# Moving the expert adds and the next tokens' normalisation within VectorE's order of an attention unit

## The chip, the core and the metric

The kernel runs on one core of one Trainium2 chip. A core has TensorE (PE, matmuls; PEld are its weight loads), VectorE (DVE), ScalarE (ACT), GpSimd (POOL) and SyncE (SP, which here only starts transfers). Each runs its own list of instructions in order and waits on semaphores for the others. The metric is the time of one execution on the device, in microseconds (us). Before the change it is 2947.99 us, the median of 3 runs (2947.88 to 2950.78).

## The reference, cut to what matters

Two layers: a state-space block and a mixture of experts, then cross attention and a quantised feed-forward, each on a layer-normalised `x` and added back to it. What the change touches is where the second half of the experts' result is added and normalised, and the attention that consumes it:

```python
# experts: each token's 8 expert rows, weighted, are added to the token
out = jnp.zeros_like(x).at[tok].add(y * w[:, None])

def _layernorm(x, axis=-1, eps=1e-05):
    m = jnp.mean(x, axis=axis, keepdims=True)
    v = jnp.var(x, axis=axis, keepdims=True)
    return (x - m) / jnp.sqrt(v + eps)

# attention: 4 batch entries of 512 tokens, 16 heads of 128
q = rmsnorm((hidden_states @ Wq).reshape(B, Sq, H, D), gq)
scores = jnp.einsum('bqhd,bkhd->bhqk', q, k) * scale
attn = jax.nn.softmax(scores, axis=-1)
out = jnp.einsum('bhqk,bkhd->bqhd', attn, v)
return out.reshape(B, Sq, H * D) @ Wo
```

## The kernel before, in words

The stages follow one another: state space, routing and dispatch, experts, attention, feed-forward. The change is inside the function `attention`, which takes 64 units: 4 batch entries times 16 heads, in the order of `pp` (8 groups) and `k` (8 units each); unit number u = 8 pp + k, and its number within a batch entry is u mod 16. Everything is written out, with no loop on the chip.

Products are made from high and low parts in fp32r, so each needs three matmuls, and each tile needs a high part (a copy, by ScalarE) and a low part (a subtraction, by VectorE out of PSUM, by GpSimd for keys and values). A unit is, on TensorE: scores of query tiles 0 and 1 (`ps_s`, two banks), the previous unit's product with the values (`ps_o`), scores 2 and 3, the next unit's queries (`ps_q`), transposes of probabilities 0 and 1 (`ps_p`), a tile of the output product (`ps_yo`), sums of squares of the queries (`ps_b`), transposes 2 and 3. Between them VectorE takes maxima (`high`) and turns them into the exponent's bias (`neg`, L2132), ScalarE takes the exponential (`prob`, L1942) with its sum, VectorE inverts the sum (`rden`, L2140), GpSimd multiplies by it (L2036). VectorE's `q_ms` (L2114) starts GpSimd's root `q_rs` (L2030), which the next unit's `neg` needs.

Beside this the same units finish the expert layer for the next batch entry. Its 512 tokens are 4 tiles of 128, each with 8 expert rows, 32 pieces in all. `gather(pp, k, i)` on GpSimd starts an indirect DMA that brings piece 3 (u mod 16) + i into a ring of 4 rows (`got_row`), and `gather_add(u, i)` on VectorE (L2167) multiplies it by its weight and adds it to `X`. Three pieces go into a unit, so units 0 to 10 of batch entries 0 to 2 carry them. When a tile has all 8 pieces, `token_stats` takes mean and variance (units `STATS`), one unit later GpSimd takes the root and VectorE `nbias`, and one further unit later the normalised tile `a_xn_row` is made, transposed by TensorE into `ps_yo` and split into `x_t`. `ended_stats` takes statistics of the batch entry that attention has finished, in units 4 to 8 and 10 of the next one.

The order is by hand, in the function `unit` of each engine. GpSimd's is: `k_t_low` of the next unit, gather 0, two normalisations, `v_s_low` of the next unit, gather 1, a token's root, two normalisations, `q_rs`, gather 2.

Of the kernel before, what the change touches and what calls it, by code (L numbers as in the profile page):

```python
# [9 lines left out]
ALU = mybir.AluOpType  # L10
ACT = mybir.ActivationFunctionType
# [56 lines left out]
def wait(eng, sem, value):  # L68

    if not isinstance(value, int) or value > 0:  # L70
        eng.wait_ge(sem, value)
# [1578 lines left out]
def attention(nc, c, m, d):  # L1650


    with ExitStack() as ctx:
# [3 lines left out]
        U = 2 * HG  # L1657
# [20 lines left out]
        xn = p.sb("a_xn_row", [P, DM])  # L1678
# [3 lines left out]
        t_rooted, t_biased, t_normed = p.sem("t_rooted"), p.sem("t_biased"), p.sem("t_normed")  # L1682
# [29 lines left out]
                for k in range(U):  # L1712
                    unit(eng, pp, k)

        STATS = (3, 5, 8, 11)

        def arriving(u, i):

# [5 lines left out]
        def token_tile(u, lag):  # L1724

            b, k = u // NH, u % NH - lag
            if b + 1 >= BATCH or k not in STATS:
                return None
            return b * ST + STATS.index(k), (b + 1) * ST + STATS.index(k)

# [183 lines left out]
        def _(act):  # L1914
# [45 lines left out]
            def before(pp, k):  # L1960
                return (pp, k - 1) if k else (pp - 1, U - 1)

            def token_norm(pp, k):
                tok = token_tile(pp * U + k, 2)
                if tok:
                    n, t = tok
                    act.wait_ge(t_biased, n + 1)
                    wait(act, t_turned, n)
                    act.activation(xn[:, :], c.X[:, t, :], ACT.Identity, scale=c.rstd[:, t:t + 1],
                                   bias=c.nbias[:, t:t + 1]).then_inc(t_normed, 1)  # L1970

            def token_part(pp, k):
                tok = token_tile(pp * U + k, 2)
                if tok:
# [13 lines left out]
            def unit(act, pp, k):  # L1988
                nxt, more = ((pp, k + 1) if k + 1 < U else (pp + 1, 0)), not is_last(pp, k)
                if more:  # L1990
                    k_part(*nxt)
                token_norm(pp, k)
                exponent(pp, k, 0)
                exponent(pp, k, 1)
                if not is_first(pp, k):
                    out_part(*before(pp, k))
                token_part(pp, k)
                if more:
                    v_part(*nxt)
                exponent(pp, k, 2)  # L2000
                exponent(pp, k, 3)
                if more:
                    q_part(*nxt)
                for qt in range(ST):
                    turned(pp, k, qt)
# [98 lines left out]
        def _(dve):  # L2104
# [56 lines left out]
            def gather_add(u, i):  # L2161
                piece = arriving(u, i)
                if piece:
                    g, t, kk = piece
                    dve.wait_ge(arrived[g % RING], 16 * (g // RING + 1))
                    wait(dve, added, g)
                    dve.scalar_tensor_tensor(out=c.X[:, t, :], in0=got[:, g % RING, :],  # L2167
                                             scalar=m.weight[:, t, kk:kk + 1], in1=c.X[:, t, :],
                                             op0=ALU.mult, op1=ALU.add).then_inc(added, 1)
# [35 lines left out]
            def token_norm(pp, k):  # L2205
                tok = token_tile(pp * U + k, 1)
                if tok:
                    n, t = tok
                    dve.wait_ge(t_rooted, n + 1)
                    dve.scalar_tensor_tensor(out=c.nbias[:, t:t + 1], in0=bn2[:, 0:1], scalar=-1.0,  # L2210
                                             in1=c.rstd[:, t:t + 1], op0=ALU.mult, op1=ALU.mult).then_inc(t_biased, 1)

            def token_part(pp, k):
                tok = token_tile(pp * U + k, 2)
                if tok:
                    n, t = tok
                    low(x_part(t, 1), ps_y[:, :].rearrange("p (k l) -> p k l", k=KD), x_part(t, 0), t_high, n + 1, t_low)
# [41 lines left out]

            def unit(dve, pp, k):  # L2260
                nxt, more = ((pp, k + 1) if k + 1 < U else (pp + 1, 0)), not is_last(pp, k)
                u = pp * U + k
                maxima(pp, k, 0)
                if u:
                    gather_add(u - 1, 1)
                reciprocals(pp, k, 0)
                if not is_first(pp, k):
                    out_part(*before(pp, k))
                token_part(pp, k)
                maxima(pp, k, 1)  # L2270
                if u:
                    gather_add(u - 1, 2)
                reciprocals(pp, k, 1)
                if more:
                    q_part(*nxt)
                turned(pp, k, 0)
                turned(pp, k, 1)
                gather_add(u, 0)
                if k >= HG:
                    add(pp, 0, k - HG)  # L2280
                elif pp:
                    add(pp - 1, 1, k)
                if more:
                    q_mean_part(*nxt)
                turned(pp, k, 2)
                turned(pp, k, 3)
                token_stats(pp, k)
                token_norm(pp, k)
                ended_stats(pp, k)
# [326 lines left out]
```

## Time and profile before

The profiled execution took 2947.99 us; the span from its first to its last instruction is 2946.6 us.

| | busy, us | share of the span |
|---|---|---|
| PE | 2458.6 | 83% |
| PEld | 1739.2 | 59% |
| DVE | 1898.2 | 64% |
| ACT | 1265.7 | 43% |
| POOL | 1540.6 | 52% |

In the profile L2132 is line 2132 of the kernel, an instruction is written out<-in, and x256 says how many there are. A timeline's row has the start, the duration, the engine, line and operation, and in brackets how long the engine had been idle before it and what ended that. Starts are in us from the span's start. Attention runs from about 1834 to 2772 us. A share of busy time is a mean over stages with different limits, so what the change is worth has to be read in this stage alone.

### The profile page before, as it was taken

To read this page: it belongs to the slowest core of one execution; us is meant where nothing else is said; L and a number is where in the kernel's file an instruction comes from. 1 tells how busy PE (TensorE), PEld (TensorE's weight loads), DVE (VectorE), ACT (ScalarE), POOL (GpSimd) and SP (SyncE) were. 2 spreads that over 40 slices of the span, in tenths; PEclk is the share of its full clock that TensorE was granted. 3 is DMA by queue.
4 is the path that set the end of the run, shared out by engine and by line. 5 is a ranking of instruction groups with operands and counts; after the bars stand their busy time and mean duration, and the time that the engine had idled before them with its cause. 6 is when DMAs were issued, how large, how long until landed. Compare 5 with 4: busy or idle time off the path is not lost. (4 is left out here: it accounts for less than half of the span.)

```text
span 2946.6 us, 42001 instructions
## 1 busy us (share of the span) xinstructions
PE 2458.6 (83%) x11156; PEld 1739.2 (59%) x11174; DVE 1898.2 (64%) x3134; ACT 1265.7 (43%) x2486; POOL 1540.6 (52%) x1262
## 2 busy tenths in 40 slices
PE   5868776577426889999999992999999999999797
PEld 1323332266315667777777771778777777877553
DVE  5999999967104634674444445776776676556586
ACT  3565554242204633332222221555555555555375
POOL 1656555533570066667666626764664665444122
PEclk7989898978757989999999995999999999999999
DMA  4979797635453399998788745543543453333101
GB/s 167 294 249 297 251 291 252 228 143 207 188 219 126 126 324 343 305 336 288 252 258 265 263 141 182 161 155 113 184 148 117 148 174 122 101 128 101 58 1 58
DMA packets 271499, 572.07 MB, mean 194 GB/s; under 512 B 26993, under 2 KB 92657, under 8 KB 270593
## 3 DMA queue, kind: packets, MB, share of 16 engines
q1 hardware_dynamic: 218080, 381.54, 39.0%
q0 software_dynamic: 44032, 167.80, 17.1%
q10 hardware_dynamic: 9248, 21.11, 2.1%
q8 instruction: 60, 0.98, 0.1%
q14 instruction: 79, 0.64, 0.1%
HBM read 361.69 MB, written 208.67 MB: 194 GB/s over the span
## 5 line engine op out<-in xcount | busy, mean ns | idle before, releaser
L555 POOL TENSOR_TENSOR b_u<-du,bc 128x1024 f32<-128x1024 f32 x128 | 301.2, 2353 | 238.6 <-DVE c_state L626 117.2
L409 PE MATMUL ps_y<-c_state,ident 128*128 128x512 f32 x512 | 278.5, 672 | 154.2 <-DVE c_state L626 154.2
L1942 ACT ACTIVATE prob<-ps_s,neg,q_rs 128x512 f32<-128x512 f32 x256 | 197.1, 774 | 265.8 <-DVE neg L2132 265.8
L617 DVE TENSOR_TENSOR_SCAN state<-ps_decay,b_u 128x1024 f32<-128x1024 f32 x128 | 292.5, 2285 | 11.0
L1459 PE MATMUL ps_o<-w_dn,hid_t 96*128 x632 | 297.5, 593 | 0.0
L409 PEld LDWEIGHTS ps_y<-c_state,ident 128*128 128x128 f32 x512 | 96.1, 205 | 320.5 <-DVE c_state L626 239.1
L1495 ACT ACTIVATE silu_g<-ps_gu 128x192 f32<-128x192 f32 x159 | 52.6, 331 | 532.4 <-PE ps_gu L1440 527.4
L2036 POOL TENSOR_SCALAR prob<-prob,rden 128x512 f32<-128x512 f32 x256 | 175.6, 695 | 199.9 <-DVE rden L2140 199.9
L471 ACT ACTIVATE ps_decay<-delta,a_neg 128x511 f32<-128x511 f32 x256 | 166.0, 681 | 226.0 <-DVE state L617 225.4
L1440 PE MATMUL ps_gu<-w_gu_high,rows_t_high 128*128 (+1 forms) x636 | 228.4, 359 | 11.4 <-POOL w_gu_low L1325 8.5
L1325 POOL TENSOR_TENSOR w_gu_low<-raw_gu,w_gu_high 128x1536 fp32r<-128x1536 f32 x64 | 223.5, 3492 | 11.7 <-POOL w_gu_high L1323 11.7
L1581 DVE TENSOR_TENSOR hid<-silu_g,ps_gu 128x192 f32<-128x192 f32 x159 | 56.3, 354 | 247.0 <-ACT silu_g L1495 246.9
L1440 PE MATMUL ps_gu<-w_gu_high,rows_t_low 128*128 (+1 forms) x636 | 215.0, 338 | 0.0
L1440 PE MATMUL ps_gu<-w_gu_low,rows_t_high 128*128 (+1 forms) x636 | 214.5, 337 | 0.0
L1916 ACT ACTIVATE prob_t_high<-ps_p 128x512 fp32r<-128x512 f32 x256 | 140.6, 606 | 129.3 <-PE ps_p L1830 129.3
L98 POOL DMA_INDIRECT rows_dram<-xn,pos_row x128 | 127.2, 994 | 129.2 <-DVE pos_row L1013 66.2
L2108 DVE TENSOR_TENSOR prob_t_low<-ps_p,prob_t_high 128x512 fp32r<-128x512 f32 x256 | 164.3, 684 | 40.2 <-ACT prob_t_high L1916 39.7
L1787 PE MATMUL ps_q<-x_t,w_q 128*128 128x512 f32 x768 | 188.7, 395 | 1.5 <-DVE x_t L2108 1.5
L1140 PE MATMUL ps_kk<-kv_w,kv_ctx 128*128 x384 | 100.5, 422 | 101.5 <-ACT kv_k L1175 51.5
L626 DVE TENSOR_TENSOR c_state<-state,bc 128x1024 f32<-128x1024 f32 x128 | 176.4, 1379 | 0.0
L1787 PEld LDWEIGHTS ps_q<-x_t,w_q 128*128 128x128 f32 x768 | 146.4, 191 | 33.6 <-issue 1.9
L2124 DVE TENSOR_REDUCE high<-ps_s 128x1 f32<-128x512 f32 x256 | 163.6, 680 | 2.2 <-PE ps_s L1787 2.0
(336 smaller groups left out, 5978.5 us busy)
## 6 DMA issues: line engine op xcount, KB each, us to landing
bc<-bc_dram SPq DMA_DIRECT2D x128, 512.0 KB, 6.0
raw_gu<-in_gate_up POOLq DMA_DIRECT2D x64, 768.0 KB, 5.9
rows<-rows_dram SPq DMA_DIRECT2D x160, 256.0 KB, 4.7
y_dram<-y SPq DMA_DIRECT2D x158, 256.0 KB, 4.5
rows_dram<-zeros SPq DMA_DIRECT2D x46, 768.0 KB
w_q<-wq_dram SPq DMA_DIRECT2D x64, 512.0 KB, 3.6
w_o<-wo_dram SPq DMA_DIRECT2D x16, 2048.0 KB, 10.1
w_dn<-in_down POOLq DMA_DIRECT2D x64, 384.0 KB, 6.4
```

Of the source, the lines that this page charges most:

```text
L409: mm = pe.matmul(ps_y[e][:, :], c.ident[:, :], c_state[:, q % 2, g, :], start=False, stop=False)
L471: e = act.activation(decay[q % 2][:, g * SEQ + 1:(g + 1) * SEQ], slot(delta, n)[:, 1:], ACT.Exp, scale=a_neg[:, i:i + 1])
L555: pool.tensor_tensor(out=b_u[:, q % 2, :, :], in0=slot(du, n).rearrange("p (a l) -> p a l", a=1).broadcast_to([P, G, SEQ]), in1=bc[:, g % ...
L617: dve.tensor_tensor_scan(state[:, q % 2, :], decay[q % 2][:, :], b_u[:, q % 2, :, :].rearrange("p g l -> p (g l)"), 0.0, ALU.mult, ALU.add ...
L626: dve.tensor_tensor(out=c_state[:, q % 2, :, :], in0=state[:, q % 2, :].rearrange("p (g l) -> p g l", g=G), in1=bc[:, g % BR, 1, :, :], op ...
L1325: pool.tensor_tensor(out=flat(w_gu[1]), in0=raw_gu[slot][:, :], in1=flat(w_gu[0]), op=ALU.subtract).then_inc(gu_ready, 1)
L1440: mm = pe.matmul(ps_gu[par][:, :], rows_t[par][x][:, k, :], w_gu[w][:, ds1(slot), k, :].rearrange("p a f -> p (a f)"), start=n == 0, stop= ...
L1459: mm = pe.matmul(ps_o[par][:, :], hid_t[par][:, k, :], w_dn[:, ds1(slot), k, :].rearrange("p a f -> p (a f)"), start=k == 0, stop=k == 1)
L1787: mm = pe.matmul(out, lhs[a], rhs[b], start=i == 0, stop=i == n - 1)
L1942: act.activation(prob[:, qt, :], ps_s[qt % 2][:, :], ACT.Exp, scale=q_rs[:, k % 2, qt:qt + 1], bias=neg[:, qt:qt + 1], accum_out=den[:, qt ...
L2036: pool.tensor_scalar(out=prob[:, qt, :], in0=prob[:, qt, :], scalar1=rden[:, qt:qt + 1], scalar2=1.0, op0=ALU.mult, op1=ALU.mult).then_inc ...
L2108: dve.tensor_tensor(out=out, in0=ps, in1=hi, op=ALU.subtract).then_inc(sem, 1)
```

## The change

VectorE's order in a unit changes in three places, and one piece of work changes its engine. `gather_add` of piece 1 was done in the following unit, behind its first `neg`; it is now done in its own unit, between the third and fourth low parts. Piece 2 was added behind the second `neg` of the following unit; it is now added ahead of the second maxima there. Piece 0 was added behind the second low part, now ahead of it. The normalisation of a token tile, on ScalarE two units after the statistics, is now on VectorE one unit after them, directly behind `nbias`. Since piece 1 is in `X` one unit earlier, the statistics of tile 0 stand in unit 2 instead of 3 and those of tile 3 in unit 10 instead of 11.

```diff
-        STATS = (3, 5, 8, 11)
+        STATS = (2, 5, 8, 10)
...
-            def token_norm(pp, k):
-                tok = token_tile(pp * U + k, 2)
-                if tok:
-                    n, t = tok
-                    act.wait_ge(t_biased, n + 1)
-                    wait(act, t_turned, n)
-                    act.activation(xn[:, :], c.X[:, t, :], ACT.Identity, scale=c.rstd[:, t:t + 1],
-                                   bias=c.nbias[:, t:t + 1]).then_inc(t_normed, 1)
...
-                token_norm(pp, k)
                 exponent(pp, k, 0)
...
                                              in1=c.rstd[:, t:t + 1], op0=ALU.mult, op1=ALU.mult).then_inc(t_biased, 1)
+                    dve.wait_ge(t_biased, n + 1)
+                    wait(dve, t_turned, n)
+                    dve.tensor_scalar(out=xn[:, :], in0=c.X[:, t, :], scalar1=c.rstd[:, t:t + 1],
+                                      scalar2=c.nbias[:, t:t + 1], op0=ALU.mult, op1=ALU.add).then_inc(t_normed, 1)
...
-                u = pp * U + k
                 maxima(pp, k, 0)
-                if u:
-                    gather_add(u - 1, 1)
                 reciprocals(pp, k, 0)
                 if not is_first(pp, k):
                     out_part(*before(pp, k))
                 token_part(pp, k)
+                if pp * U + k:
+                    gather_add(pp * U + k - 1, 2)
                 maxima(pp, k, 1)
-                if u:
-                    gather_add(u - 1, 2)
                 reciprocals(pp, k, 1)
                 if more:
                     q_part(*nxt)
                 turned(pp, k, 0)
+                gather_add(pp * U + k, 0)
                 turned(pp, k, 1)
-                gather_add(u, 0)
...
                 turned(pp, k, 2)
+                gather_add(pp * U + k, 1)
                 turned(pp, k, 3)
                 token_stats(pp, k)
                 token_norm(pp, k)
```

VectorE's order in unit 2, from its first `neg` to `q_ms`, before. `X<-got_row` is an expert add, `prob_t_low` are the low parts of the probabilities, and the maxima are TENSOR_REDUCE:

```order
L2132 TENSOR_TENSOR neg<-high,q_rs 128x2
L2167 SCALAR_TENSOR_TENSOR X<-got_row,weight,X 128x512
L2140 RECIPROCAL rden<-a_den 128x2
L2108 TENSOR_TENSOR o_t_low<-ps_o,o_t_high 128x512
L2124 TENSOR_REDUCE high<-ps_s 128x1 x2
L2132 TENSOR_TENSOR neg<-high,q_rs 128x2
L2167 SCALAR_TENSOR_TENSOR X<-got_row,weight,X 128x512
L2140 RECIPROCAL rden<-a_den 128x2
L2108 TENSOR_TENSOR q_t_low<-ps_q,q_t_high 128x512
L2108 TENSOR_TENSOR prob_t_low<-ps_p,prob_t_high 128x4x128 x2
L2167 SCALAR_TENSOR_TENSOR X<-got_row,weight,X 128x512
L2114 TENSOR_SCALAR q_ms<-ps_b 128x4
```

The same unit after, from `o_t_low` to the fourth low part's place (line numbers are about ten lower):

```order
L2098 TENSOR_TENSOR o_t_low<-ps_o,o_t_high 128x512
L2157 SCALAR_TENSOR_TENSOR X<-got_row,weight,X 128x512
L2114 TENSOR_REDUCE high<-ps_s 128x1 x2
L2122 TENSOR_TENSOR neg<-high,q_rs 128x2
L2130 RECIPROCAL rden<-a_den 128x2
L2098 TENSOR_TENSOR q_t_low<-ps_q,q_t_high 128x512
L2098 TENSOR_TENSOR prob_t_low<-ps_p,prob_t_high 128x4x128
L2157 SCALAR_TENSOR_TENSOR X<-got_row,weight,X 128x512
L2098 TENSOR_TENSOR prob_t_low<-ps_p,prob_t_high 128x4x128
L2104 TENSOR_SCALAR q_ms<-ps_b 128x4
L2098 TENSOR_TENSOR prob_t_low<-ps_p,prob_t_high 128x4x128
L2157 SCALAR_TENSOR_TENSOR X<-got_row,weight,X 128x512
```

The adds behind the two `neg` are gone from there; one stands ahead of the second maxima, one between the first two low parts, one between the last two.

The end of a VectorE unit with a token's normalisation, after; before, `nbias` was followed by the maxima at once:

```order
L2098 TENSOR_TENSOR prob_t_low<-ps_p,prob_t_high 128x4x128
L2157 SCALAR_TENSOR_TENSOR X<-got_row,weight,X 128x512
L2098 TENSOR_TENSOR prob_t_low<-ps_p,prob_t_high 128x4x128
L2200 SCALAR_TENSOR_TENSOR nbias<-a_bn,rstd 128x1
L2204 TENSOR_SCALAR a_xn_row<-X,rstd,nbias 128x512
L2114 TENSOR_REDUCE high<-ps_s 128x1 x2
L2122 TENSOR_TENSOR neg<-high,q_rs 128x2
```

Two more instructions, an add and the normalisation, stand between the third low part and the next unit's maxima. GpSimd's own list keeps its order, apart from the tokens' roots, which come one unit earlier for tiles 0 and 3.

## Rows read from the trace of the kernel before

**Rows 1.** Windows: stretch and its length, then busy (x) of PE, PEld, DVE, ACT, POOL

```profile
2532.84:2588.91 56.07, 55.18 (x291) 45.92 (x290) 32.33 (x64) 31.73 (x69) 25.20 (x29) 1.00 0.36 113
2092.50:2106.99 14.49, 14.18 (x75) 11.32 (x74) 10.88 (x21) 7.82 (x18) 10.25 (x10) 1.00 0.40 126
```

**Rows 2.** Timeline of VectorE, from unit 18's first `neg` to unit 19's

```profile
2095.49 1.00 DVE L2132 TENSOR_TENSOR neg<-high,q_rs 128x2 f32<-128x2 f32 x1
2096.41 0.74 DVE L2167 SCALAR_TENSOR_TENSOR X<-got_row,weight,X 128x512 f32<-128x512 f32 x1
2098.19 0.17 DVE L2140 RECIPROCAL rden<-a_den 128x2 f32<-128x2 f32 x1 [1.04 <-ACT prob L1942]
2098.68 0.69 DVE L2108 TENSOR_TENSOR o_t_low<-ps_o,o_t_high 128x512 fp32r<-128x512 f32 x1 [0.32 <-ACT o_t_high L1916]
2099.28 1.28 DVE L2124 TENSOR_REDUCE high<-ps_s 128x1 f32<-128x512 f32 x2
2100.60 0.62 DVE L2132 TENSOR_TENSOR neg<-high,q_rs 128x2 f32<-128x2 f32 x1
...
2105.69 0.74 DVE L2167 SCALAR_TENSOR_TENSOR X<-got_row,weight,X 128x512 f32<-128x512 f32 x1
...
2106.95 0.15 DVE L2114 TENSOR_SCALAR q_ms<-ps_b 128x4 f32<-128x4 f32 x1
...
2108.67 1.28 DVE L2124 TENSOR_REDUCE high<-ps_s 128x1 f32<-128x512 f32 x2
2109.99 0.96 DVE L2132 TENSOR_TENSOR neg<-high,q_rs 128x2 f32<-128x2 f32 x1
```

**Rows 3.** Timeline of GpSimd and, in the last row, ScalarE, same stretch

```profile
2096.63 1.38 POOL L2044 DMA_INDIRECT got_row<-y_dram,pos_row  x1 [0.16 <-issue]
2098.57 1.37 POOL L2036 TENSOR_SCALAR prob<-prob,rden 128x512 f32<-128x512 f32 x2 [0.56 <-DVE rden L2140]
2099.92 1.28 POOL L2024 TENSOR_TENSOR v_s_low<-raw_v,v_s_high 128x512 fp32r<-128x512 f32 x1
...
2107.29 1.04 POOL L2030 TENSOR_TENSOR q_rs<-q_ms,power 128x4 f32<-128x4 f32 x1 [2.64 <-DVE q_ms L2114]
2108.53 1.06 POOL L2044 DMA_INDIRECT got_row<-y_dram,pos_row  x1 [0.20 <-ACT k_t_high L1916]
2109.61 1.30 POOL L2018 TENSOR_TENSOR k_t_low<-raw_k,k_t_high 128x512 fp32r<-128x512 f32 x1
...
2096.53 0.78 ACT L1942 ACTIVATE prob<-ps_s,neg,q_rs 128x512 f32<-128x512 f32 x1 [2.58 <-DVE neg L2132]
```

**Rows 4.** Groups by line in attention, 1830 to 2770 us

```profile
L2167 DVE SCALAR_TENSOR_TENSOR X<-got_row,weight,X 128x512 f32<-128x512 f32 x96 | 71.9, 749 | 0.2 <-DMA got_row<-y_dram,pos_row 0.2
```

**Rows 5.** Timeline of VectorE and GpSimd around unit 26's first `neg`

```profile
2214.16 1.91 DVE L2132 TENSOR_TENSOR neg<-high,q_rs 128x2 f32<-128x2 f32 x1
...
2213.73 1.04 POOL L2059 TENSOR_TENSOR rstd<-f_vare,power 128x4 f32<-128x4 f32 x1
2214.76 1.28 POOL L2018 TENSOR_TENSOR k_t_low<-raw_k,k_t_high 128x512 fp32r<-128x512 f32 x1
```

**Rows 6.** Timeline of VectorE and GpSimd in attention's prologue

```profile
1821.48 0.85 DVE L2238 SCALAR_TENSOR_TENSOR nbias<-f_bn,rstd 128x1 f32<-128x1 f32 x1
1822.37 1.46 DVE L2241 TENSOR_SCALAR prob<-X,rstd,nbias 128x512 f32<-128x512 f32 x1
...
1821.06 1.26 POOL L2018 TENSOR_TENSOR k_t_low<-raw_k,k_t_high 128x512 fp32r<-128x512 f32 x1
1822.29 1.25 POOL L2024 TENSOR_TENSOR v_s_low<-raw_v,v_s_high 128x512 fp32r<-128x512 f32 x1
```

**Rows 7.** Instructions of lines 2241, 2210, 2044: ns min/median/max; landings of line 2044

```profile
L2241 DVE TENSOR_SCALAR prob<-X,rstd,nbias x4: 546/547/1455, 1797.4 to 1822.4; 128x512 f32<-128x512 f32 x4
...
L2210 DVE SCALAR_TENSOR_TENSOR nbias<-a_bn,rstd x12: 150/150/1660, 1906.3 to 2491.6; 128x1 f32<-128x1 f32 x12
...
DMA to landing us min/median/max: 3.3/5.1/7.7
```

## The prediction, on record before the changed kernel ran

> **What bounds the kernel now.** The change touches only the attention stage, so I read that stage from the inside: the windows first, then the timeline of one unit, engine by engine, then what each engine waits for. The kernel works through 64 units (one head of one batch entry each), and a unit begins where TensorE starts the scores of its first query tile. Four units late in the stage, which add no expert rows, take 56.07 us, so 14.02 us each, with TensorE busy for 55.18 of it [rows 1]: that is TensorE's floor. Unit 18, the third of the second batch entry, which adds three expert rows, takes 14.49 us [rows 1]. TensorE has the same matmuls there, so something else sets the pace.
>
> The timeline of that unit shows what. Follow VectorE's first `neg` (minus the maximum times the scale) round to the next unit's. It ends at 2095.49 + 1.00 = 2096.49, and the next one at 2109.99 + 0.96 = 2110.95 [rows 2]: 14.46 us, the unit's own length. Backwards from 2110.95: `neg` should take 0.16 us and took 0.96, and it ended 0.04 us after GpSimd's `k_t_low` (2109.61 + 1.30 = 2110.91 [rows 3]). That subtraction started when GpSimd was done with a gather's DMA (2108.53 + 1.06), which followed `q_rs` (2107.29 + 1.04), which waited for VectorE's `q_ms`, ending at 2107.10 [rows 2, 3]. And `q_ms` stands at the end of VectorE's and ScalarE's own chain, which began with the second `neg`, ended at 2101.22. So the loop is first `neg`, ScalarE's two exponentials, `o_t_low`, the maxima of the second half, second `neg`, its exponentials, `q_t_low`, two low parts, one add of an expert row, `q_ms`, then GpSimd's root, gather and `k_t_low`. Whatever is put on it is paid in full; TensorE's floor lies 0.47 us below this unit's length.
>
> Now the three adds of a unit. The one of piece 1 starts right behind the first `neg` (2096.41 [rows 2]); behind it VectorE still sat idle for 1.04 us until ScalarE had the exponentials done (row of `rden`). So it costs nothing. The one of piece 2 stands in the same kind of hole behind the second `neg`. Only piece 0, at 2105.69, is on the loop.
>
> **The change part by part.**
>
> *Piece 2, moved ahead of the second maxima.* It leaves a free hole and comes between `o_t_low` and the maxima, on the loop. VectorE would reach it at 2099.28, where the maxima start now [rows 2]. An add takes 0.749 us [rows 4], 0.74 in this unit. But GpSimd is then in the second of its two normalisations (2098.57 + 1.37 = 2099.94, the second from about 2099.26) and goes on without a gap to `v_s_low` (2099.92 to 2101.20 [rows 3]). Both read SBUF, and the add reads two SBUF operands, as `neg` does. That such VectorE instructions stand still while GpSimd's run is in the rows: both `neg` of this unit ended 0.02 to 0.04 us after a GpSimd subtraction [rows 2, 3], and the added normalisation's twin in the prologue took 1.46 us beside one, against 0.55 us for the same form alone [rows 6, 7]. No row has an expert add beside a normalisation, so I bound it:
> - not held at all: the add runs 2099.28 to 2100.02, the maxima (1.28, started 0.08 early as all of them are) to 2101.22, second `neg` to 2101.42: 0.20 us later than now, since `v_s_low` holds it to 2101.22 anyway.
> - held until the normalisation ends, and served before `v_s_low`: add 2099.94 to 2100.68, maxima to 2101.88, `v_s_low` pushed to 2100.68 to 2101.96, `neg` done at about 2102.02: 0.80 us later.
> - held through `v_s_low` too: add 2101.20 to 2101.94, maxima to 2103.14, `neg` to 2103.34: 2.12 us later.
>
> Does a waiting VectorE instruction get in between two GpSimd ones? The rows say both. A `neg` that waited from 2214.16 was passed over at the end of `rstd` (2214.77) and ended at 2216.07, 0.03 us after the `k_t_low` behind it [rows 5]. An `nbias` that waited from 1821.48 ended at 1822.33, just as `k_t_low` gave way to `v_s_low`, and then the normalisation behind it was held by `v_s_low` [rows 6]. The second pair is two long GpSimd instructions, as here, so I take 0.80 and keep both ends.
>
> The Trainium skill, "SBUF — State Buffer", section "Who interferes with whom", says that a VectorE instruction with two SBUF inputs and a GpSimd instruction that reads SBUF exclude one another, and that the second one to issue blocks until the first finishes. By that rule the add, which asks before `v_s_low`, is served in between, 0.80 us; the first `neg` of [rows 5] does not agree with it, the `nbias` of [rows 6] does.
>
> *Piece 1, moved to the unit's end, between the third and fourth low part.* With 0.80 us on everything, `q_ms` ends at 2107.90, `q_rs` runs 2108.09 to 2109.13. VectorE's third low part (0.69 us, as `o_t_low` [rows 2]) starts at 2107.82, so the add asks at 2108.42, while the root runs. If the root holds it, as [rows 5] show for a root and a `neg`, it runs 2109.13 to 2109.87. The gather's DMA starts at 2109.33; beside an add such an instruction ends 0.86 us after the add (2096.63 + 1.38 against 2096.41 + 0.74 [rows 2, 3]), so at 2110.73 and not 2110.39: 0.34 us more for `k_t_low` and the next first `neg`. VectorE's own path (fourth low part to 2110.47, maxima to 2111.67) is just covered by that, `k_t_low` ending at 2112.05. Bounds: 0 if the root does not hold the add, 0.34 if it does; I take 0.34.
>
> *Piece 0, one place forward.* The same instructions stand before `q_ms` as before, and GpSimd is idle there: 0.
>
> So 0.80 + 0.34 = 1.14 us per unit that carries piece 2. There are 96 adds [rows 4], 32 for each of three batch entries, three to a unit, so ten such units each: 30 x 1.14 = 34 us.
>
> *The tail of VectorE's unit.* Token statistics and the norm follow the fourth low part. Now VectorE's maxima end at 2109.95 by [rows 2] and `neg` only at 2110.95, so about 0.8 us of tail is covered. After, 2111.67 against 2112.09, 0.2 us is. That is some 0.6 us of lost cover for each of 12 statistics (7 us) and, a little less, for the eight tails with statistics of finished tokens between the batches (4 us). The normalisation leaves ScalarE's place ahead of the first exponential; that frees nothing, since there ScalarE waits 2.58 us for `neg` [rows 3]. On VectorE it adds 0.55 us [rows 7] to twelve tails, about 0.4 of it beyond the cover, 5 us; if `k_t_low` holds it, 1.46 as in [rows 6]. Against that, `nbias`, 0.15 us, now sometimes waits up to 1.66 us [rows 7] and moves to another place: minus 2 to 3 us. Sum 14.
>
> *Arrivals.* Piece 2's DMA is issued at 2108.53, 7.1 us before its add now, about 5.6 to 6 us after the change. Landings take 3.3 to 7.7 us, 5.1 in the middle [rows 7]: a few units wait up to a microsecond or more, 2 us in all. Token tiles finished one unit sooner (units 2 and 10 of 16) give nothing: the next batch's queries are wanted only at unit 15.
>
> Sum: 34 + 14 + 2 = 50 us. The profiled execution took 2947.99 us, its span 2946.6, and it is the median of the three runs, so 2998 us.
>
> **The rivals.**
> - *Passed over each time:* the add waits through `v_s_low`. 30 x (2.12 + 0.34) = 74, the tails 14, twelve normalisations held by `k_t_low` 9: 97, so 3045 us. For it: [rows 5]. Against: [rows 6].
> - *Hardly held:* normalisation and root do not block the add. 30 x 0.20 = 6, tails with 0.4 us less cover in some twenty units, 6: 2960 us. For it: no row shows a normalisation holding anything. Against: it reads SBUF as the subtractions do.
> - *Not slower:* the second `neg` waits for `v_s_low` already (0.62 us where 0.16 would do, [rows 2]), so an add in front of the maxima is paid by that wait. This decides if the maxima still end by 2101.2, which by the sum above misses by 0.06 to 0.20 us even where the add is not held; a start of the add a tenth earlier would do. Then only the `nbias` waits go, 3 us: 2945 us. Against: it also needs the last add and the norm hidden in the tail.
>
> **How the numbers follow.** Forecast (served between) 0.42, passed over 0.30, hardly held 0.16, not slower 0.12. A measurement of this kernel tells about 0.2% (5.9 us) from no change; of the last case two thirds lie within that, one third below. Faster 0.04, same 0.08, slower 0.88. The range 2957 to 3050 holds the forecast and the first two rivals and leaves out the last and what lies beyond.
>
> **What the profile after would show.** The loop from first `neg` to first `neg` in a plain gathering unit: 15.6 us if I am right, 16.9 if passed over, 14.7 if hardly held; the four late units stay at 14.02. The expert add before the maxima shows 1.4 us or so, or 2.6, or 0.74 at its shortest; the second add of the unit's end about 1.4 if the root holds it. TensorE waits longer before the third scores, for `prob`, and before the last transposes, for `prob_t_low`. Wrong would be a unit at 14.5 us with an unheld add, or stretches outside 1834 to 2475 us that change.

## The result

The changed kernel takes 3003.39 us (median of 4 runs, 2993.46 to 3008.31) against 2948.28 us (2947.88 to 2950.78) for the kernel before: a ratio of 1.0183, with an interval of 1.0167 to 1.0199. It is slower by about 55 us; 2998 us was forecast. Its profiled execution took 3005.93 us, of which the span is 3004.3 us. The page says of the engines, in order TensorE, its weight loads, VectorE, ScalarE, GpSimd:

```profile
PE 2476.1 (82%) x11156; PEld 1752.0 (58%) x11174; DVE 1905.5 (63%) x3146; ACT 1259.6 (42%) x2474; POOL 1534.1 (51%) x1262
```

The twelve normalisations have gone from ScalarE's count to VectorE's, and VectorE is busy for only 7.3 us more than before, while the span grew by 57.7. An instruction that is held counts as busy while it stands, so this sum hides changes that cancel in part: the adds, `nbias` and the normalisations come to 34.7 us more, the `neg` to 18.9 us less. Only the twelve normalisations, 0.55 us each, are work that VectorE did not have before; most of the added time is waiting. The yardstick used from here on is the length of attention, from the end of its first `neg` to the end of its last: 917.2 us before. In the changed kernel the `neg` line reads (shortest, median and longest in ns, first and last start):

```profile
L2122 DVE TENSOR_TENSOR neg<-high,q_rs x128: 160/161/952, 1842.1 to 2810.5; 128x2 f32<-128x2 f32 x128
```

That is 968.5 us, 51.3 us more. The other 6.4 us of the span lie outside attention, and over all the kernels profiled here that remainder moves between 2023 and 2036 us in no order that follows the edits, so they are not put down to the change. One execution was profiled of each kernel; how steady the yardstick is shows in the last batch entry, which gathers nothing: from the first `neg` of its first unit to that of its last it took 213.4 to 213.8 us in all of them but the last experiment's, which changes these units too (210.0).

The windows of the changed kernel, columns as in [rows 1]: the four late units, then units 18, 20 and 23:

```profile
2589.48:2645.54 56.06, 55.17 (x291) 45.91 (x290) 32.33 (x64) 31.73 (x69) 25.13 (x29) 1.00 0.36 114
2117.01:2132.15 15.14, 14.22 (x76) 11.32 (x74) 10.54 (x21) 7.94 (x17) 9.88 (x10) 1.00 0.38 121
2147.67:2166.01 18.34, 15.25 (x80) 11.80 (x78) 13.71 (x24) 8.42 (x18) 9.66 (x10) 1.00 0.59 208
2197.65:2216.79 19.14, 16.34 (x80) 12.99 (x78) 14.47 (x26) 8.32 (x18) 9.68 (x10) 0.91 0.35 99
```

The late units stand where they stood, at 14.02 us each [rows 1]. Unit 18 went from 14.49 [rows 1] to 15.14. Units 20 and 23, in the same batch entry, take 18.3 and 19.1. (The last three columns are TensorE's granted clock as a share of full speed, the DMA engines' share and GB/s. The 0.91 does not explain the length of unit 23: unit 39, the same one of the next batch entry, took 19.14 at 1.00.) (Here a stretch begins where TensorE starts a unit; in what follows a unit's loop is counted from the end of one first `neg` to the end of the next.) So there are two sizes of loss, and the timelines show one mechanism for each. VectorE from the end of unit 17 to unit 18's second `neg`, then GpSimd:

```profile
2117.66 0.75 DVE L2157 SCALAR_TENSOR_TENSOR X<-got_row,weight,X 128x512 f32<-128x512 f32 x1
...
2120.24 0.76 DVE L2122 TENSOR_TENSOR neg<-high,q_rs 128x2 f32<-128x2 f32 x1
...
2123.80 1.20 DVE L2157 SCALAR_TENSOR_TENSOR X<-got_row,weight,X 128x512 f32<-128x512 f32 x1
2124.91 1.28 DVE L2114 TENSOR_REDUCE high<-ps_s 128x1 f32<-128x512 f32 x2
2126.22 0.16 DVE L2122 TENSOR_TENSOR neg<-high,q_rs 128x2 f32<-128x2 f32 x1
...
2117.34 1.04 POOL L2020 TENSOR_TENSOR q_rs<-q_ms,power 128x4 f32<-128x4 f32 x1 [2.63 <-DVE q_ms L2104]
...
2123.08 1.37 POOL L2026 TENSOR_SCALAR prob<-prob,rden 128x512 f32<-128x512 f32 x2 [0.97 <-DVE rden L2130]
2124.42 1.72 POOL L2014 TENSOR_TENSOR v_s_low<-raw_v,v_s_high 128x512 fp32r<-128x512 f32 x1
```

Three things are to be seen. The add ahead of the maxima asked at 2123.80, was held until the normalisations ended at 2124.45, and ended 0.55 us later: 1.20 us instead of 0.75. `v_s_low` then gave way and took 1.72 us instead of 1.28 [rows 3]; the maxima went on beside it and the second `neg` was not held, so it ended at 2126.38, 5.38 us after the first, where before it was 4.73 [rows 2]. And the add at the end of unit 17 (2117.66) ran in 0.75 us, wholly beside the root `q_rs`, which did not hold it. Up to its second `neg` the unit pays 0.65 us, and a plain unit pays no more than that: unit 17's loop went from 14.47 to 15.12 us. (Unit 18 also has a tile's statistics in its tail now, 15.54.)

The large loss, from the tail of unit 19 into unit 20, VectorE first:

```profile
2149.58 2.05 DVE L2200 SCALAR_TENSOR_TENSOR nbias<-a_bn,rstd 128x1 f32<-128x1 f32 x1
2151.67 0.55 DVE L2204 TENSOR_SCALAR a_xn_row<-X,rstd,nbias 128x512 f32<-128x512 f32 x1
2153.45 0.16 DVE L2122 TENSOR_TENSOR neg<-high,q_rs 128x2 f32<-128x2 f32 x1
2156.41 0.68 DVE L2098 TENSOR_TENSOR x_t<-ps_yo,x_t 128x512 fp32r<-128x512 f32 x1
2157.01 1.85 DVE L2157 SCALAR_TENSOR_TENSOR X<-got_row,weight,X 128x512 f32<-128x512 f32 x1
2160.09 0.16 DVE L2122 TENSOR_TENSOR neg<-high,q_rs 128x2 f32<-128x2 f32 x1
...
2149.20 1.08 POOL L2034 DMA_INDIRECT got_row<-y_dram,pos_row  x1 [0.18 <-ACT k_t_high L1916]
2150.31 1.30 POOL L2008 TENSOR_TENSOR k_t_low<-raw_k,k_t_high 128x512 fp32r<-128x512 f32 x1
2155.69 1.36 POOL L2026 TENSOR_SCALAR prob<-prob,rden 128x512 f32<-128x512 f32 x2 [2.96 <-DVE rden L2130]
2157.03 1.28 POOL L2014 TENSOR_TENSOR v_s_low<-raw_v,v_s_high 128x512 fp32r<-128x512 f32 x1
```

`nbias` is one column and needs 0.15 us. It asked 0.38 us into a gather's DMA and was let go at 2151.63, when the `k_t_low` behind that DMA had ended at 2151.61: 2.05 us. The normalisation, the maxima and the first `neg` came behind it. Then the tile's `x_t` low part, 0.68 us of work, delayed the add until 2157.01. The probabilities' normalisations on GpSimd ended at 2157.05, but `v_s_low` went first and the add ended at 2158.86, 0.55 us after it: 1.85 us. This is the "passed over" case, and the second `neg` comes 6.64 us after the first, where in units with an `x_t` part it was 4.87 before. In all nine units with such a part and an add it is 6.63 to 6.66 us.

Over the stage (the changed kernel by line; shortest, median and longest in ns):

```profile
L2157 DVE SCALAR_TENSOR_TENSOR X<-got_row,weight,X x96: 740/745/1870, 1851.9 to 2517.4; 128x512 f32<-128x512 f32 x96
L2200 DVE SCALAR_TENSOR_TENSOR nbias<-a_bn,rstd x12: 151/1649/2072, 1901.7 to 2533.7; 128x1 f32<-128x1 f32 x12
```

The adds' mean went from 749 ns [rows 4] to 924, `nbias`'s median from 150 ns [rows 7] to 1649. Counted from one unit's start on TensorE to the next, 30.4 of the 51.3 us lie in nine units, the fifth, eighth and eleventh of each of the three gathering batch entries (4, 7 and 10 counted from 0). In those the `x_t` low part lies in front of the add, and the unit ahead ends with an `nbias`, which in six of the nine is held for 2 us. Most of the rest, some 19 us, lies in the 21 other units in which a piece 2 is added; the batch entry without gathers did not change. (The first gathering entry lost 18.0 us, the others 17.0 and 16.3. In its units 1 to 3 TensorE's granted clock was 0.82 to 0.88, against 1.00 in the kernel before.) Another cut tells the two places apart: from first to second `neg`, where piece 2 is, all units together pay 30.2 us, 16.4 of it in the nine, and behind the second `neg` they pay the other 21.1. TensorE's waits, of the kernel before and then after, in attention (total, times, longest):

```profile
PE ps_s L1787 <- ACT prob L1942: 13.0, 22, 2.0
PE ps_p L1830 <- DVE prob_t_low L2108: 2.0, 5, 0.5
```

```profile
PE ps_s L1787 <- ACT prob L1942: 20.3, 19, 2.2
PE ps_p L1830 <- DVE prob_t_low L2098: 19.3, 43, 0.6
```

So TensorE is late at the two places that the prediction named.

### The profile page after: what moved, and what is told of

Its sections match the earlier page's. It is cut to its first block and busy times, and to the rows that moved or that the text cites. A ratio compares the mean times of both kernels' runs of the same rounds, so it can differ in the third digit from the quotient of the medians.

```text
span 3004.3 us, 42000 instructions
## 1 busy us (share of the span) xinstructions
PE 2476.1 (82%) x11156; PEld 1752.0 (58%) x11174; DVE 1905.5 (63%) x3146; ACT 1259.6 (42%) x2474; POOL 1534.1 (51%) x1262
## 3 DMA queue, kind: packets, MB, share of 16 engines
q0 software_dynamic: 44032, 167.80, 16.7%
```

## The experiments

**One part at a time.** The first three each make one of the moves on the kernel before.

```diff
                 token_part(pp, k)
-                maxima(pp, k, 1)
                 if u:
                     gather_add(u - 1, 2)
+                maxima(pp, k, 1)
```

> Only piece 2's add is moved, from behind the second neg to ahead of the second maxima; everything else is the kernel before. Port theory (GpSimd's running instruction holds a VectorE instruction with two SBUF operands): 0.65 us in each of 21 plain gathering units, where the add is held for some 0.5 us by the normalisation, and about 1.8 us in the nine units with a token's x_t, where v_s_low gets in first: 14 + 16 = 30 us, so 2978 us; adds of about 1.2 and 1.85 us in the trace. Length theory (the add costs its 0.66 us on the loop and nothing holds it): 30 x 0.66 = 20 us, so 2968 us, adds of 0.74 us.

Measured: 2966.77 us against 2941.97, ratio 1.0085 (1.0063 to 1.0106); attention 938.9 us, +21.8. The time by itself is nearer to the length theory's 20 us than to the 30 of the port theory; the rows decide. The adds are not 0.74 us long there but 1.20 in unit 18 and 1.88 in unit 21, which has an `x_t` part. In unit 18 the loop went from 14.46 to 15.12 us, and first to second `neg` from 4.73 to 5.40, as in the changed kernel; in the nine units with an `x_t` part it went from 4.87 to between 6.46 and 6.66. Both of the prediction's cases occur in one kernel. Two more units (4 and 36) were passed over, 6.65 us: there the add had waited 0.8 and 0.9 us for its row to arrive. From first to second `neg` all this is 31.9 us; 10 of it come back later in the units, which is what the expectation left out.

```diff
                 maxima(pp, k, 0)
-                if u:
-                    gather_add(u - 1, 1)
                 reciprocals(pp, k, 0)
...
                 turned(pp, k, 2)
+                gather_add(u, 1)
                 turned(pp, k, 3)
```

> Only piece 1's add is moved, from behind the first neg to between the third and fourth low part. Port theory: the root does not hold it (0.74 us in the changed kernel's trace), the tail of a plain unit is covered for 1.0 us by q_rs, gather and k_t_low, so plain units stay at 14.5 us, and only tails with statistics or a held nbias lose cover: 5 to 12 us, so 2953 to 2960 us. Length theory: 0.66 us in each of 33 units, 22 us, so 2970 us. My prediction's step (the root holds it, 0.34 us each): 10 us plus the tails.

Measured: 2969.5 us, ratio 1.0085 (1.0056 to 1.0114); attention 941.2 us, +24.1. More than twice the 10 us that the sum gave this move, and more than the 5 to 12 expected of the port theory; the 22 us of the length theory are near. But length is not what the units show: unit 18's loop grew by 0.25 us, to 14.70, and unit 20's by 2.3, not each by 0.66. The rows around unit 18's first `neg` show that the root has no part in it:

```profile
2101.83 0.74 DVE L2167 SCALAR_TENSOR_TENSOR X<-got_row,weight,X 128x512 f32<-128x512 f32 x1
...
2104.41 0.48 DVE L2132 TENSOR_TENSOR neg<-high,q_rs 128x2 f32<-128x2 f32 x1
...
2101.94 1.58 POOL L2044 DMA_INDIRECT got_row<-y_dram,pos_row  x1 [0.19 <-issue]
2103.55 1.31 POOL L2018 TENSOR_TENSOR k_t_low<-raw_k,k_t_high 128x512 fp32r<-128x512 f32 x1
```

The add asked 0.08 us after the root's end and is unheld. It is the gather's DMA that takes 1.58 us beside it instead of 1.06 [rows 3], and `k_t_low` and `neg` come later with it. In the units with `nbias` the add makes VectorE reach it later, inside that DMA, and it is then held, 1.80 us in unit 20, whose loop took 16.82 us against 14.53. The twelve `nbias` took 16.7 us together, against 6.6 in the kernel before.

```diff
-                token_norm(pp, k)
                 exponent(pp, k, 0)
...
                                               in1=c.rstd[:, t:t + 1], op0=ALU.mult, op1=ALU.mult).then_inc(t_biased, 1)
+                    dve.tensor_scalar(out=xn[:, :], in0=c.X[:, t, :], scalar1=c.rstd[:, t:t + 1],
+                                      scalar2=c.nbias[:, t:t + 1], op0=ALU.mult, op1=ALU.add).then_inc(t_normed, 1)
```

> Only the normalisation is moved from ScalarE to VectorE behind nbias, with the old STATS and the old places of the adds. Port theory: nbias still starts at about 1.68 us of the unit, before k_t_low is at hand, so it and the normalisation run unheld (0.15 and 0.55 us) in units 7 and 10 of a batch entry, within the cover: 0 to 5 us, so 2948 to 2953 us. Rival (the normalisation itself is what makes the units with nbias 3 to 4 us longer in the changed kernel): nine such units and 25 us, so 2973 us.

Measured: 2965.99 us, ratio 1.0091 (1.0066 to 1.0116); attention 936.8 us, +19.7. My expectation of 0 to 5 us was wrong, and the rival's 25 us, by which the normalisation itself makes these units long, was near. At the end of unit 20, VectorE then GpSimd:

```profile
2138.16 0.15 DVE L2200 SCALAR_TENSOR_TENSOR nbias<-a_bn,rstd 128x1 f32<-128x1 f32 x1
2138.34 2.35 DVE L2204 TENSOR_SCALAR a_xn_row<-X,rstd,nbias 128x512 f32<-128x512 f32 x1
...
2137.98 1.09 POOL L2034 DMA_INDIRECT got_row<-y_dram,pos_row  x1 [0.19 <-ACT k_t_high L1916]
2139.09 1.31 POOL L2008 TENSOR_TENSOR k_t_low<-raw_k,k_t_high 128x512 fp32r<-128x512 f32 x1
```

`nbias`, asked 0.18 us into the DMA, was not held. The normalisation, asked 0.36 us into it, waited through the rest of the DMA and all of `k_t_low` and took 2.35 us instead of 0.55. So 0.18 us decide over 1.8 us. Seven of the twelve normalisations are held like this.

Some 4.5 of the 19.7 us, in three units, came at second hand, through TensorE's clock. In unit 37 of this run TensorE waited for the late exponentials, and then the product for the next queries took longer than in unit 36 (last row):

```profile
2384.43 0.50 PE L1787 MATMUL ps_s<-k_t_high,q_t_high 128*128 128x512 f32 x1 [2.07 <-ACT prob L1942]
2386.32 4.16 PE L1787 MATMUL ps_q<-x_t,w_q 128*128 128x512 f32 x12
...
2369.08 2.92 PE L1787 MATMUL ps_q<-x_t,w_q 128*128 128x512 f32 x12
```

The granted clock of the unit was 0.91, and its loop was 17.07 us, where unit 21, its twin in the batch entry before, had 1.00 and 15.47. Units 23 and 39 did the same after waits of 2.08 and 2.10 us; unit 21 had waited 2.06 us and kept its clock. So single units of a profiled run differ by 1.5 us for this reason, and the smaller steps below are to be read with that in mind.

The three moves alone give 21.8 + 24.1 + 19.7 = 65.6 us. The changed kernel, which has piece 0's move and the earlier statistics as well, has 51.3: the sum of parts is no measure of this change. That the parts share holds is tested below for one pair.

**Taking parts back out of the changed kernel.** Piece 2 goes back behind the second `neg`:

```diff
                 token_part(pp, k)
+                maxima(pp, k, 1)
                 if pp * U + k:
                     gather_add(pp * U + k - 1, 2)
-                maxima(pp, k, 1)
```

> The changed kernel with piece 2's add put back behind the second neg. Port theory: it gives back what piece 2 cost, 0.65 us in 21 units and 1.8 us in nine, 30 us: 3003 to 2973 us; nbias in units 4, 7 and 10 of a batch entry is still held for some 2 us, so these units stay near 16.5 us. Length theory: 20 us back, 2983 us.

Measured: 2983.71 us, ratio 1.0144 (1.0125 to 1.0164); attention 949.1 us, 19.4 less than the changed kernel, where the port theory had expected 30 us and the length theory 20. The adds' longest is 798 ns, so no add is held; `nbias` still has a median of 1236. From first to second `neg` it does give back 30 us, but 10.7 of them are lost again behind the second `neg`, as in the first experiment. Next, the normalisation goes back to ScalarE, `nbias` stays:

```diff
+                token_norm(pp, k)
                 exponent(pp, k, 0)
...
-                    dve.tensor_scalar(out=xn[:, :], in0=c.X[:, t, :], scalar1=c.rstd[:, t:t + 1],
-                                      scalar2=c.nbias[:, t:t + 1], op0=ALU.mult, op1=ALU.add).then_inc(t_normed, 1)
```

> The changed kernel with the normalisation back on ScalarE; nbias stays on VectorE at the tail. If the first VectorE instruction of the tail that needs the second path pays the hold, nbias still takes some 2.05 us and only the 0.55 us of the normalisation go: 7 us, attention 961 us. If the normalisation is what is held, 20 us go: attention 949 us.

Measured (a single run): 2986.82 us, attention 962.1 us, 6.4 less, about the length of twelve normalisations of 0.55 us. (One add, in unit 24, for whose row VectorE waited 0.4 us, was passed over in addition, so the match is not exact.) It is `nbias` that is held, median 1652 ns here too, so what is behind it matters little. Third, `nbias` and the normalisation both go ahead of the third low part, where GpSimd is between instructions:

```diff
                     q_mean_part(*nxt)
+                token_norm(pp, k)
                 turned(pp, k, 2)
...
                 token_stats(pp, k)
-                token_norm(pp, k)
                 ended_stats(pp, k)
```

> The changed kernel with nbias and the normalisation moved ahead of the third low part, so that they ask before GpSimd starts the gather's DMA. If what makes units with them 2 to 3 us longer is that they are held from within that DMA to the end of k_t_low, nbias takes 0.15 and the normalisation 0.55 us here, and each of twelve tails gives back about 1.5 us: attention 968.5 to some 950 us, 2985 us. If their length alone counts, nothing changes: 968 us, 3003 us.

Measured: 2983.9 us, ratio 1.0136 (1.0114 to 1.0158); attention 955.5 us, 12.9 less. Not quite the 950 expected, but of the size. The same work on the same engine, now neither held nor holding:

```profile
2130.01 0.15 DVE L2200 SCALAR_TENSOR_TENSOR nbias<-a_bn,rstd 128x1 f32<-128x1 f32 x1
2130.19 0.56 DVE L2204 TENSOR_SCALAR a_xn_row<-X,rstd,nbias 128x512 f32<-128x512 f32 x1
```

**Both taken out.** Piece 2 back behind the second `neg`, and `token_norm` early:

> The changed kernel with piece 2 back behind the second neg, and nbias and the normalisation ahead of the third low part: what is left is piece 1 at the unit's end and the work of the normalisation, unheld. Attention was 949.0 us with piece 2 alone put back and 955.5 with the normalisation alone moved forward, of 968.5. Hold theory: nearly all that is left above 917.2 is piece 1's lost cover, 0.2 to 0.6 us a unit, so 928 to 937 us. If the two relieve the same thing and overlap: 945 us or more.

Measured (a single run): 2960.05 us, attention 932.4 us. With this the 51.3 us fall into three steps, each between two runs: before to here +15.2 (piece 1 without its hole, an unheld normalisation on VectorE, and with them piece 0's place and the earlier statistics, which no run changes alone), here to the previous experiment +23.1 (piece 2), and on to the changed kernel +12.9 (the hold at the unit's end). They are one order of adding the parts; another would share them out differently, and each rests on one profiled execution at either end.

**Is it the second operand that is held?** The kernel of the first experiment, with a statistics instruction on the arrived row (one SBUF operand, 128x512) in the add's place. It leaves 30 of the rows out of `X`:

```diff
+                    if i == 2:
+                        dve.bn_stats(probe[:, g % 2, :], got[:, g % RING, :]).then_inc(added, 1)
+                        return
```

> As the run with only piece 2's add ahead of the second maxima, but piece 2 is not added: in its place stands a statistics instruction of nearly the same length (0.68 us) that reads one SBUF operand, so the 30 rows are left out of the sum. Measured from the first neg to the last, attention takes 917.2 us before and 938.9 with the add there. If GpSimd's instructions hold only VectorE instructions that need the second operand's path, this one runs at its own 0.68 us, v_s_low at 1.28, and the second neg comes 0.15 us later in plain units and 0.6 in the nine with x_t: attention 921 to 926 us. If length is what costs, 0.68 stands for 0.74 and attention stays at 937 us or more.

Measured (a single run): 2958.48 us, attention 927.4 us, +10.2, 1.4 above the upper end of the one expectation and 9.6 under the other. VectorE in unit 18, then GpSimd:

```profile
2101.04 0.68 DVE L2169 BATCH_NORM_STATS2 a_probe<-got_row 128x6 f32<-128x512 f32 x1
...
2102.95 0.16 DVE L2133 TENSOR_TENSOR neg<-high,q_rs 128x2 f32<-128x2 f32 x1
...
2100.33 1.37 POOL L2037 TENSOR_SCALAR prob<-prob,rden 128x512 f32<-128x512 f32 x2 [0.56 <-DVE rden L2141]
2101.68 1.28 POOL L2025 TENSOR_TENSOR v_s_low<-raw_v,v_s_high 128x512 fp32r<-128x512 f32 x1
```

At the same place, of nearly the same length, beside the same normalisation, it takes 0.68 us; over all 30 it was 0.682 to 0.696. First to second `neg` is 4.86 us, 0.13 more than with nothing there, because the second `neg`'s own wait for `v_s_low` (0.62 us, [rows 2]) pays for most of it. From first to second `neg` all units pay 14.0 us, where the adds cost 31.9, and 5.0 of it are waits of six statistics instructions for a row that had not arrived, which is why the length came out above the expectation. So most of what the move costs is the hold. The Trainium skill, "SBUF — State Buffer", section "Who interferes with whom", says that a VectorE instruction with at most one SBUF input does not contend with GpSimd outside the modes that use both ports, and that one with two does if GpSimd's instruction reads SBUF. Both rows agree with that. What the run does not separate: the statistics instruction also writes 6 columns where the add writes 512. `nbias`, with two operands, writes a single column and is held; the normalisation has one operand of 512 columns and is held too (2.35 us in the third experiment). Whether it runs in such a mode no run here shows, so the number of operands is not the whole account.

**Do the parts multiply?** The first and third experiments' edits together:

> Piece 2 ahead of the second maxima and the normalisation on VectorE together, piece 1 at its old place behind the first neg, old STATS. Alone they lengthened attention (first neg to last, 917.2 us before) by 21.8 and 19.7 us. Hold theory: with piece 2's 0.65 us the fourth low part follows q_ms without a pause, so nbias and the normalisation ask about 0.1 to 0.3 us ahead of the gather's DMA, are not held (0.15 and 0.55 us), and cost next to nothing: 939 to 945 us. Additive theory (each move has its price): 917.2 + 21.8 + 19.7 = 958.7 us.

Measured: 2981.94 us, ratio 1.0103 (1.0071 to 1.0134); attention 946.9 us, +29.7 where the two alone give 41.5. 1.9 us above the hold theory's range, 11.8 below the additive theory's 958.7. At the end of unit 20:

```profile
2155.93 0.15 DVE L2200 SCALAR_TENSOR_TENSOR nbias<-a_bn,rstd 128x1 f32<-128x1 f32 x1
2156.12 0.56 DVE L2204 TENSOR_SCALAR a_xn_row<-X,rstd,nbias 128x512 f32<-128x512 f32 x1
...
2156.22 1.09 POOL L2034 DMA_INDIRECT got_row<-y_dram,pos_row  x1 [0.19 <-issue]
```

Both ask before the DMA starts, and neither is held; only the first of the twelve normalisations is, 2.37 us, having asked 0.35 us into the DMA. The normalisation's price depends on when VectorE arrives.

**The other way: into the holes.** If VectorE's waits for the exponentials are free and the unit's end is not, then moving work out of the path should win. First piece 0 alone, from ahead of `q_ms` to the hole behind the second `rden`, on the kernel before:

```diff
                 reciprocals(pp, k, 1)
+                gather_add(u, 0)
...
                 turned(pp, k, 1)
-                gather_add(u, 0)
```

> The kernel before with only piece 0's add moved, from behind the second low part to between the second rden and q_t_low, where VectorE is idle for 0.81 us. It tells how much of the gain of the version with everything in idle stretches (attention 893.7 us against 917.2) comes from this one place. If the loop is as read, plain gathering units go from 14.46 to 14.02 us and the first ones without an output product from 13.87 to 13.2: some 12 to 15 us, attention 902 to 905 us. If GpSimd's normalisations, which the add now runs ahead of, become the bound: 914 us or more.

Measured (a single run): 2957.31 us against 2947.98, attention 919.7 us, +2.5 where 12 to 15 less were expected. A miss, and of the same kind as my forecast's. (6.7 us of the difference in time lie outside attention.) The plain units did what was expected, 14.46 to 14.03 us. But a shorter path brings VectorE to `nbias` at another moment; at the end of unit 20:

```profile
2143.18 1.68 DVE L2210 SCALAR_TENSOR_TENSOR nbias<-a_bn,rstd 128x1 f32<-128x1 f32 x1
...
2142.41 1.09 POOL L2044 DMA_INDIRECT got_row<-y_dram,pos_row  x1 [0.19 <-issue]
2143.53 1.31 POOL L2018 TENSOR_TENSOR k_t_low<-raw_k,k_t_high 128x512 fp32r<-128x512 f32 x1
```

Asked 0.77 us into the DMA, it is held to the end of `k_t_low`, and units 20 and 22 take 1.5 us longer than before. Then the whole tail goes too: the statistics into the two holes, `token_norm` (here `nbias` alone, the normalisation stays on ScalarE) ahead of the third low part.

```diff
                     gather_add(u - 1, 1)
+                    token_stats(*before(pp, k))
...
                     gather_add(u - 1, 2)
+                ended_stats(pp, k)
                 reciprocals(pp, k, 1)
+                gather_add(u, 0)
...
-                gather_add(u, 0)
...
+                token_norm(pp, k)
                 turned(pp, k, 2)
                 turned(pp, k, 3)
-                token_stats(pp, k)
-                token_norm(pp, k)
-                ended_stats(pp, k)
```

> The kernel before with more of VectorE's work in its idle stretches: piece 0's add between rden and q_t_low (0.81 us idle there), a token's statistics behind piece 1's add, those of finished tokens behind piece 2's, nbias ahead of the third low part. By the loop, plain gathering units then go from 14.46 us to TensorE's 14.02, and units with statistics too; attention 917 us to 893 to 900 us, so 20 us faster than before, ratio 0.993. If instead TensorE's own waits set the pace, 0 to 5 us.

Measured: 2923.05 us against 2943.14, ratio 0.9924 (0.9906 to 0.9942), so faster than both kernels; attention 893.7 us, 23.5 less than before. Its `nbias` took 144 to 152 ns in all twelve cases, the plain gathering units take 14.0 us, TensorE's floor, and those with an `x_t` part 14.5.

## The prediction, step by step

- **The loop through VectorE sets the unit** ([rows 2, 3]): borne out. The four late units stayed at 14.02, and the last kernel shows the other side: with the path emptied, gathering units reach that same floor.
- **Piece 2, 0.80 us in each of 30 units, 24 us.** The mechanism of "served between" was seen in 21 units, at 0.65 us. The prediction let the held add run its whole 0.74 us after the release; the row has only 0.55 us of it behind the normalisation. In the nine other units the rival "passed over" held, some 1.8 us each, where it had 2.12. The step that failed is taking one case for all 30: the `x_t` low part (0.68 us) stands between `o_t_low` and the add in nine of them, and no step looked at it. 24 us against 23.1 for adding piece 2 last but one and 21.8 for piece 2 alone. That is luck: the two cases make 30 us up to the second `neg`, and a part comes back behind it, for which the sum had no term.
- **Piece 1, the root holds the add, 0.34 us, 10 us.** Wrong: the add asks inside `q_rs` and takes 0.75 us. The term is 0 in a plain unit of the changed kernel. Of the `neg` of [rows 5], 1.31 of 1.91 us lie in `k_t_low`, behind the root; what kept it during the 0.6 us beside the root is open. The move is not free for that: alone it cost 24.1 us, 10 of it in longer `nbias`.
- **Piece 0, nothing:** no run makes that move alone, but unit 17's loop is accounted for without it (4.73 to 5.38 us up to the second `neg`, 9.74 behind it in both kernels).
- **Tails, 14 us.** The sum for piece 1 and the tails was 24; the two steps that hold them, 15.2 and 12.9, give 28. The term that was mis-sized is `nbias`: credited with 2 to 3 us fewer waits, it took 16.7 us in twelve instructions, 10 us more than the 6.6 before and some 15 more than unheld. The prediction named `k_t_low` holding the normalisation as a possibility (1.46 us); it was mostly `nbias` in front that was held, and by more.
- **Arrivals, 2 us:** 0.2 us in the waits for a transfer.

So 2998 stood near 3003 because a term too large (10 us from the root, part of piece 2 in plain units) and terms too small (the nine units, the holds of `nbias`) came out even, which is luck. The forecast's sign and place were found by the profile; its sizes were only partly.

The profile after, against what was said of it: the loop in a plain unit 15.1, neither 15.6 nor 14.7; the add before the maxima 1.20 (1.4 forecast) and 1.85 (2.6 for "passed over"); the second add not near 1.4; TensorE's two waits grew, from 13.0 to 20.3 us and from 2.0 to 19.3.

## What to carry to other kernels

Where a loop runs through several engines, look for the holes of the engine in question: work in one is free, and the same work a few instructions on is paid nearly in full (0.65 us of 0.74). Then look at which instruction asks for what the other engine holds, and how far into the other engine's instruction it does: here a one-column instruction of 0.15 us cost 2 us by asking 0.2 us later. Look at units of every make, not at one that is typical: the rare ones (nine of 64, counted from TensorE's start) held more than half of the loss.

## What the hardware showed that was not expected

**When a VectorE instruction is passed over.** `nbias` and the normalisation were held or not by when they asked, counted from the start of the gather's DMA that has `k_t_low` behind it: up to 0.24 us not held (`nbias` 0.15 us, the third experiment; both instructions, the one that joins the first and third); from 0.35 to 0.88 us held to `k_t_low`'s end (2.05 and 2.35, and 1.68 or 1.80 where it asked later). The first `nbias` of the changed kernel does not fit: it asked 1.06 us in, 0.07 us ahead of `k_t_low`, and took 0.15 us. What stands next on GpSimd matters. Ahead of unit 26's first `neg` in the changed kernel a root follows the DMA, and `nbias`, asked at 0.37 us, is not held:

```profile
2250.65 0.19 DVE L2200 SCALAR_TENSOR_TENSOR nbias<-a_bn,rstd 128x1 f32<-128x1 f32 x1
...
2250.28 1.09 POOL L2034 DMA_INDIRECT got_row<-y_dram,pos_row  x1 [0.19 <-ACT k_t_high L1916]
2251.39 1.08 POOL L2049 TENSOR_TENSOR rstd<-f_vare,power 128x4 f32<-128x4 f32 x1
2252.46 1.28 POOL L2008 TENSOR_TENSOR k_t_low<-raw_k,k_t_high 128x512 fp32r<-128x512 f32 x1
```

The Trainium skill, "SBUF — State Buffer", section "Who interferes with whom", says that the two engines' claims exclude one another and that who issues first keeps the other out. By what is written there, an add that asks at 2157.01 is ahead of a `v_s_low` that starts at 2157.03; the trace of unit 20 does not agree, since `v_s_low` ran its 1.28 us and the add had to wait. 0.02 us is little, but in eight of the nine such units the add asked 0.02 to 0.04 us ahead and lost, and `nbias` lost when it asked 0.7 us ahead of `k_t_low`. What would fit both is that a GpSimd subtraction with nothing left to wait for lays its claim before its row begins, while the instruction ahead is still running. That is argued, not shown: it fits the two adds, most `nbias` rows and [rows 5], but not the `nbias` of [rows 6], which asked 0.42 us into `k_t_low` and was served between it and `v_s_low`. No run settles that, and the point between 0.24 and 0.35 us was not looked for.

**What holds what.** Beside the root `q_rs` an add took 0.75 us, beside the normalisation 1.20. By what the Trainium skill, "SBUF — State Buffer", section "Who interferes with whom", says of two SBUF inputs, the root, which reads SBUF, should have held the add; the row does not agree with that. A gather's DMA took up to 1.58 us beside an add, against 1.06.
